# Layer 0 one-hots by 512-wide comparisons with broadcast columns

**Profile.** How to read it: one execution, slowest core, us unless ns; L and a number is a source line. 1 busy time by engine, 2 the same in 40 slices (tenths; PEclk the granted TensorE clock), 3 DMA queues, 4 the chain that set the end, 5 groups by cost and what they waited for, 6 DMA issues and landing times. The chain is left out here.

```text
span 11278.8 us, 208343 instructions
## 1 busy us (share of the span) xinstructions
PE 5935.4 (53%) x50106; PEld 4931.4 (44%) x50106; DVE 5287.6 (47%) x22491; ACT 2351.0 (21%) x7559; POOL 8221.5 (73%) x7493
## 2 busy tenths in 40 slices
PE   3444444454444444666119989989744444444441
PEld 2333333343333333566118878878733333333331
DVE  6666666445555655777102222232343333333335
ACT  1111111228888401000000020020122222222221
POOL 6777777327777776677777757757578888888886
PEclk9999999975555555777559989989855555555555
DMA  3222223454444432666115545545455555555554
GB/s 103 74 80 81 79 80 78 145 94 104 104 104 105 93 78 61 167 171 167 27 32 180 180 140 180 170 149 180 137 112 102 99 96 105 96 99 102 96 105 104
DMA packets 1088614, 1257.15 MB, mean 111 GB/s; under 512 B 626272, under 2 KB 901294, under 8 KB 1062958
## 3 DMA queue, kind: packets, MB, share of 16 engines
q1 hardware_dynamic: 579552, 1021.71, 28.4%
q0 software_dynamic: 411136, 160.33, 13.8%
q10 hardware_dynamic: 97840, 74.18, 2.7%
HBM read 1042.72 MB, written 212.81 MB: 111 GB/s over the span
## 5 line engine op out<-in xcount | busy, mean ns | idle before, releaser
L472 POOL DMA_INDIRECT gathered_p<-table_l,index_p x3136 | 3057.9, 975 | 1006.6 <-issue 932.8
L1991 POOL DMA_INDIRECT sum<-summed_p,row_index_p x1568 | 2464.8, 1572 | 526.0 <-issue 470.6
L512 PE MATMUL chunk_sum_p<-onehot_p,gathered_p 128*48 128x128 f32 x6272 | 1504.6, 421 | 1738.5 <-issue 932.7
L1066 POOL DMA_INDIRECT gathered_p<-table_l,index_p x1632 | 1564.1, 958 | 655.2 <-issue 477.0
L512 PEld LDWEIGHTS chunk_sum_p<-onehot_p,gathered_p 128*48 128x48 f32 x6272 | 1137.8, 195 | 2034.1 <-issue 1180.3
L1097 PE MATMUL block_sum_p<-parts_p,counts_p 128*128 128x144 bf16 x19992 | 1316.6, 229 | 0.0
L1097 PEld LDWEIGHTS block_sum_p<-parts_p,counts_p 128*128 128x128 fp8e4 x19992 | 1278.9, 99 | 41.8 <-issue 41.8
L858 POOL DMA_INDIRECT cells<-count_p,cell_index_p x1024 | 1005.2, 982 | 319.3 <-issue 261.7
L2012 PE MATMUL hid_ps_p<-attr_t_p,filter_w_p 80*96 80x256 f32 x784 | 452.1, 680 | 921.2 <-DMA attr_t_p<-in_ea_t 921.2
L1087 PE MATMUL chunk_sum_p<-onehot_p,gathered_p 128*48 128x128 f32 x3264 | 435.2, 283 | 703.3 <-DMA gathered_p<-table_l,index_p 547.7
L2162 DVE TENSOR_TENSOR msg_p<-msg_p,msg_part_p 128x196 f32<-128x196 f32 x392 | 142.5, 364 | 1355.2 <-ACT msg_part_p L2103 1355.0
(11 more groups left out here) (248 smaller groups left out, 9904.2 us busy)
## 6 DMA issues: line engine op xcount, KB each, us to landing
counts_p<-cells SPq DMA_DIRECT2D x408, 784.0 KB
cells<-zero_cells_row_p SPq DMA_DIRECT2D x68, 1568.0 KB
line_p<-in_src_lines SPq DMA_DIRECT2D x392, 256.0 KB, 3.3
line_p<-in_dst_lines SPq DMA_DIRECT2D x392, 256.0 KB
dst_b_p<-in_dst_lines SPq DMA_DIRECT2D x98, 1024.0 KB
src_b_p<-in_src_lines SPq DMA_DIRECT2D x98, 1024.0 KB
gathered_p<-table_l,index_p POOLq DMA_INDIRECT x4768
attr_p<-in_attr SPq DMA_DIRECT2D x98, 384.0 KB, 3.4
```

The lines of the kernel that those rows point to most:

```text
L472: pool.indirect_dma_start(gathered[c][:, j, :], None, table, bass.IndirectOffsetOnAxis(ap=index[c // HC][:, t:t + 1], axis=0),).then_inc(r ...
L512: mm = pe.matmul(chunk_sum[c % PB][0:F, 0:WIN], gathered[c][:, j, 0:F], onehot[c % OH][:, j, :], start=(j == 0), stop=(j == 3))
L1066: pool.indirect_dma_start(gathered[c][:, j, :], None, table_l2, bass.IndirectOffsetOnAxis(ap=index[c // HC][:, t:t + 1], axis=0),).then_in ...
L1991: pool.indirect_dma_start(sums[(c % 2) * 4 + j], bass.IndirectOffsetOnAxis(ap=index[c // HC][:, t:t + 1], axis=0), summed[c % 4][:, j, :], ...
```

**Starting point.**

| what | value |
|---|---|
| time, median of 3 | 11264.07 us (11261.23 to 11265.95) |
| profiled execution, its time and its span | 11280.7 us, 11278.8 us |
| busy VectorE (DVE), GpSimd (POOL), TensorE (PE) | 5287.6, 8221.5, 5935.4 us |
| DVE comparisons into `cell_lo`, line 660, whole program | x1568, 573.5 us busy |
| DVE comparisons into `cell_hi`, line 658, whole program | x1568, 473.2 us busy |
| gathers on POOL, line 472, layers 0 and 1 together | x3136, 3057.9 us busy, 975 ns each |
| busy in 1100 to 1600 us of the span (layer 0): POOL, DVE, PE | 381.99, 323.77, 244.17 us of 500 |

**Task.**

```python
h = jnp.maximum(_layernorm(x, axis=-1), 0.0)
m = jax.nn.relu(h[src] + edge_attr_48)                     # layer 0
neigh = jax.ops.segment_sum(m, dst, num_segments=N_NODES)
x = x + (1.0 + eps[0]) * h + neigh
...
ew = (row != col).astype(x.dtype)                          # layer 2
deg = jax.ops.segment_sum(ew, row, num_segments=n)
```

**Change tried.** In layer 0 the four comparisons of a chunk become one `tensor_tensor` of 128x512, for the destination one-hot and for both source parts: `iota` is broadcast over the four columns, and the four columns are broadcast over 128 elements. The multiplication of `cell_lo` by `other_end` moves into the setup, which makes `src_lo` -1 where the edge is a loop, so that no element of `iota` equals it. Layer 1 keeps its four comparisons, with the scale.

```diff
-                    dve.tensor_copy(src_lo[:, :], src_part[:, :]).then_inc(step, 1)
+                    dve.scalar_tensor_tensor(out=src_lo[:, :], in0=src_part[:, :], scalar=1.0, in1=other_end[:, :],
+                                             op0=ALU.add, op1=ALU.mult).then_inc(step, 1)
...
+                    dve.wait_ge(step, 8)
+                    dve.tensor_scalar(src_lo[:, :], src_lo[:, :], -1.0, None, ALU.add)
...
+                        def equal_columns(hot, col, q):
+                            return dve.tensor_tensor(hot[:, :, :], iota[:, :].unsqueeze(1).broadcast_to([P, 4, P]),
+                                                     col[:, bass.ds(q * 4, 4)].unsqueeze(2).broadcast_to([P, 4, P]),
+                                                     ALU.is_equal)
...
-                                for j in range(4):
+                                if scale_col is None:
+                                    oh = equal_columns(onehot[c % OH], rel_col, q)
+                                for j in range(4 if scale_col is not None else 0):
                                     t = q * 4 + j
-                                    if scale_col is None:
-                                        oh = dve.tensor_scalar(onehot[c % OH][:, j, :], iota[:, :],
-                                                               rel_col[:, bass.ds(t, 1)], None, ALU.is_equal)
-                                    else:
...
-                                    for j in range(4):
-                                        t = q * 4 + j
-                                        dve.tensor_scalar(cell_hi[c % 2][:, j, :], iota[:, :],
-                                                          src_hi[:, bass.ds(t, 1)], None, ALU.is_equal)
-                                        oh = dve.tensor_scalar(cell_lo[c % 2][:, j, :], iota[:, :],
-                                                               src_lo[:, bass.ds(t, 1)],
-                                                               other_end[:, bass.ds(t, 1)], ALU.is_equal, ALU.mult)
-                                    oh.then_inc(cells_ready, 1)
+                                    equal_columns(cell_hi[c % 2], src_hi, q)
+                                    equal_columns(cell_lo[c % 2], src_lo, q).then_inc(cells_ready, 1)
```

More of the change, by code:

```diff
@@ L638, in step_of @@
                                 dve.wait_ge(sum_ready, q + 1 + CPS - OH)
-                                for j in range(4):
+                                if scale_col is None:
+                                    oh = equal_columns(onehot[c % OH], rel_col, q)
+                                for j in range(4 if scale_col is not None else 0):
                                     t = q * 4 + j
-                                    if scale_col is None:
-                                        oh = dve.tensor_scalar(onehot[c % OH][:, j, :], iota[:, :],
-                                                               rel_col[:, bass.ds(t, 1)], None, ALU.is_equal)
-                                    else:
-                                        oh = dve.tensor_scalar(onehot[c % OH][:, j, :], iota[:, :],
-                                                               rel_col[:, bass.ds(t, 1)],
-                                                               scale_col[:, bass.ds(t, 1)], ALU.is_equal, ALU.mult)
+                                    oh = dve.tensor_scalar(onehot[c % OH][:, j, :], iota[:, :],
+                                                           rel_col[:, bass.ds(t, 1)],
+                                                           scale_col[:, bass.ds(t, 1)], ALU.is_equal, ALU.mult)
                                 oh.then_inc(onehot_ready, 1)
```

**Estimate beforehand.** The prediction took GpSimd's gathers to bound layer 0. Longer waits for VectorE, 0.34 us more per chunk over 392 chunks, add 133 us and setup about 2, giving 11400 us, between 11215 and 11510.

**Outcome.** About level: a run takes 0.33% more time than it did.

With the change the kernel takes 11299.08 us (11293.81 to 11308.37), the kernel before in the same comparison 11263.07 us: 36 us more, a ratio of 1.0033 with a 95% interval of 1.0022 to 1.0044. It became slower by about a quarter of what was forecast.

A forecast was written before the change was run, and what follows sets the result against it.

The forecast's parts named there:

- GpSimd paces layer 0: Layer 0: GpSimd's 1240 gathers in 1600 us set the pace; all but 13.4 us of its idle time is issue time.
- VectorE's saved time buys nothing: Layer 0: the VectorE time removed per chunk is off the path and by itself shortens nothing.
- the forecast's 1.5: Layer 0 comparisons: VectorE us saved per chunk, from 3.56 for the narrow ones to 2.1 for three wide ones.
- the mechanism: Layer 0: a gather, shortly after its start, waits for the running VectorE instruction to end; 0.95 us unheld, 1.06 held.
- the size of the wide comparisons' holds: Layer 0: three 0.70 us comparisons, gathers at random every 1.29 us, make gathers wait 0.57 us a chunk.
- The correction: Layer 0 waits: the sum overstates the kernel before by about a third, so some 0.65 us a chunk becomes 0.5.
- the holds that were there stay: Layer 0: the two remaining VectorE instructions still make gathers wait, raising 0.57 us a chunk to some 0.65.
- The forecast had 133: Layer 0: total us added by longer gather waits, 0.34 per chunk over 392 chunks.

**Why the forecast was right on the side and wrong on the size.**

**The main cause.** The kernel with the change is 36 us slower because VectorE's comparisons of the source's parts now read two tensors for 0.6 us on end, and a gather that GpSimd has begun waits for the end of such an instruction. In 1600 us, holds that end with a comparison grew from 6 to 62 us while those at the additions fell from 41 to 8: 19 ns more per gather. With these two comparisons alone made 512 wide the kernel took 11340.9 us (before 11262.8) and the mean gather 1031 ns (986). With all three 512 wide but reading one tensor each it took 11248.7 us and the gather 962 ns. With twelve 128-wide comparisons that read two tensors it took 11311.3 us and the gather 1006 ns.

**Right: GpSimd paces layer 0, and VectorE's saved time buys nothing.** VectorE was busy 760 us of 1600 in place of 1034, and none of the 274 us came back. The idle time between gathers stayed at 0.305 us; only the gather grew. (The saving is 0.85 us per chunk and not the forecast's 1.5, which added up durations that overlap; the forecast's time doesn't rest on it.)

**Right: the mechanism, in the main.** The forecast read from two gathers that a gather, soon after its start, waits for the running VectorE instruction. The trace after has it: held gathers end 0.81 to 0.83 us after the end of the instruction that held them, and unheld ones take 0.945 us in all. What was said too broadly is "the running VectorE instruction": it must have run for some time when the gather comes to its need. With two tensors 0.2 us were enough (196 of 196 gathers held), in the first 0.15 us the gather went first (none of 89 held). With one tensor, 512 wide, 0.3 us were enough (49 of 49); the 128-wide ones of the kernel before, 0.27 to 0.34 us long, held few (22 of the 158 gathers that met one at least 0.15 us after its start). The Trainium skill, page "SBUF — State Buffer", section "Who interferes with whom", says that a VectorE instruction with two SBUF inputs contends with a GpSimd instruction that reads SBUF, and that one with a single input, outside the modes that use both ports, doesn't. The runs agree on two inputs (62.1 us of holds in 1600 us). Whether the one-tensor comparisons ran in such a mode no view says: they held 12.6 us, and took half the time per element, 0.53 ns against 1.06 by the starts of 128-wide and 512-wide ones that follow each other.

**Wrong: the size of the wide comparisons' holds.** This is the step that failed. The forecast took three instructions of 0.70 us that hold over their whole length, and a gather that comes every 1.29 us at a random point. A length squared, halved and divided by 1.29, three times, gave 0.57 us per chunk, with the two additions 0.65; cut to 0.5 it was 0.34 more than before. Measured are 62.1 us over 306 chunks, 0.20, and with all other holds 0.23 (70.3 us) where the kernel before had 0.15 (47.3 us over 310): 0.08 more.

- An instruction doesn't hold in its first 0.15 to 0.2 us. With the 0.5 us that do the same formula gives an estimate of 0.29.
- Arrivals aren't random. Only 216 of 1224 gathers were held by a wide comparison, 0.71 per chunk, where at random 3 x 0.5 / 1.29 = 1.16 would have met the part that holds; each lost 0.29 us. A likely reason, not tested by itself: the next gather comes to its need 1.25 us after one was released at the end of a comparison, when two more comparisons (1.22 us) are over.
- The correction was too small. For the kernel before, with 0.2 us for each of twelve comparisons, the same sum gives 0.27 us against the 0.16 read from the trace: two thirds too much, not one third. Corrected by that the forecast would have been 0.39, or 90 us more in all.

**Wrong: the holds that were there stay.** The forecast kept those of the two additions that remain, some 0.08 us per chunk by the same formula. In the kernel before the holds at the additions were nearly all (41.0 of 47.3 us in 1600 us), and with the change they fell to 8.2. They were of two kinds. Some 22 us ended with the addition of edge rows, which tended to start just ahead of a gather's need; with a wide destination comparison it starts some 0.05 us later against the gathers (by the medians 0.04 us ahead of a gather's start before, level with it after), and the gather is first. That alone is worth something: with a small VectorE instruction put ahead of the addition in the kernel before, the kernel took 11257.1 us against 11274.7, and the mean gather 968 ns. The other 18 us fell on 33 gathers that ended with the row of four 128-wide destination comparisons; with one wide comparison in their place none did. With the destination comparison alone wide the kernel took 11250.4 against 11262.8. On top of the other two it gave back 42 us (11340.9 to 11299.1), as two tensors or as one (1.0033 and 1.0031 of the kernel before).

**The sum, redone.** Holds per gather in the stretch: 47.3 / 1240 = 38 ns before, 70.3 / 1224 = 57 after; 19 ns x 1568 gathers = 30 us, of 36 measured, with the doubt that the profiled execution of before was 17.6 us slower than its median. The forecast had 133.

**Not the cause.** With the change the granted TensorE clock fell from 2.4 to 1.2 GHz within layer 0, with TensorE busy 238 of 500 us ahead of the fall (300 to 800 us) and 474 of 1000 us behind it (900 to 1900 us); in the kernel before it stayed at 2.4 GHz from 300 to 1900 us. With the change the gather took 1004 ns in 300 to 1300 us at a mean grant of 0.77, and 1004 in 1500 to 1900 us at 0.50; with the destination comparison alone wide the grant was 1.00 and the kernel faster, with twelve narrow comparisons it was 1.00 and the kernel slower.

**What stays open.** Why the addition starts later against the gathers when the destination comparison is wide. ScalarE's copy, which waits for the same landing of rows, came at a median of 2.80 us after the end of a gather before and 2.87 after, so part of it is the landing; but it came at 2.87 too with the small instruction put in, where the comparisons are narrow. Why a gather that has begun waits for a row of four one-tensor comparisons; its other need would lie later than 0.12 us after its start. And how much of the 42 us each of the two kinds of hold is worth.

**What to carry to other kernels.**

Where GpSimd issues indirect DMAs back to back, ask of each VectorE instruction beside it how many tensors it reads, before asking how long it takes: cutting VectorE's work by merging one-tensor comparisons into two-tensor ones can slow the pacing engine. One tensor is no free pass: 512 wide it held as well, for a shorter part. An instruction's cost there is the sum over its length of the chance that a gather comes to its need at that moment, and that chance isn't uniform when both engines run in step; read from the trace where the starts fall before using a random one. And a change that only shifts a start by 0.05 to 0.2 us can be worth as much as the work it adds or removes, so measure the parts apart.

**What the runs showed of the hardware that was not expected.**

- Against two-tensor instructions the need of a gather lies in a short moment, about 0.12 us after its start; long ones that begin later leave it at 0.945 us. If the gather is first, it is VectorE that takes longer: the addition of edge rows 0.43 us in place of 0.36.
- Four 128-wide one-tensor comparisons in a row, which began 0.5 us or more after the gather's start, made a gather take 1.5 us, until 0.12 us after the last of them.
- Twelve 128-wide tensor_tensors cost no less than three 512-wide ones (11311 and 11299 us), and a gather can wait through several of them, up to 1.69 us for one gather.
- One more VectorE instruction per chunk made the kernel before faster by 0.13% (0.03 to 0.23%).
